# Value products of attention in three pieces, copied out a group later, and result rows moved on VectorE

### What is the reference?

```python
# first layer, x is (8, 512, 256)
xn = layernorm(x)
q, k, v = moveaxis((xn @ w_qkv.T).reshape(b, t, 3, 16, 16), 2, 0)
scores = einsum('bqhd,bkhd->bhqk', q, k) * SCALE + causal_bias
out = einsum('bhqk,bkhd->bqhd', softmax(scores), v)
s = out.reshape(b, t, 256) @ w_out.T
g = silu(ffn(xn))
x = x + s * g
# second layer
xn = layernorm(x)
s = hyena(xn)            # short filter, convolution by rfft, gate, projection
g = silu(mixture(xn))    # 20 experts, the 2 best of each row
x = x + s * g            # the result rows
```

### What does the change do?

The value products of a group come in three pieces: the first two key tiles after unit 1, the third after unit 5 and before the fourth head's turned scores, the fourth after them. In the round that has no scores left (s = NG + 1) they stay whole. The second head's turned scores come one unit later. ScalarE copies a group's values out at the begin of the next group's exponentials instead of after two heads. In the last stage VectorE computes the result rows of the turn before ahead of the low half of `v`, in turns 1 to 6.

```diff
@@ TensorE @@
-                def values(b, g):
+                def values(b, g, tiles):
-                    at_least(pe, S["ot_sb"], NG * b + g)
-                    if g == 0:
-                        at_least(pe, S["lg_in"], b)
-                    pe.wait_ge(S["exped"], 48 * b + 12 * (g + 1))
-                    pe.wait_ge(S["masked"], 16 * b + 4 * (g + 1))
-                    for kt in range(NT):
+                    if 0 in tiles:
+                        at_least(pe, S["ot_sb"], NG * b + g)
+                        if g == 0:
+                            at_least(pe, S["lg_in"], b)
+                        pe.wait_ge(S["exped"], 48 * b + 12 * (g + 1))
+                        pe.wait_ge(S["masked"], 16 * b + 4 * (g + 1))
+                    for kt in tiles:
                         for j in range(GH):
                             last = pe.matmul(PS[32 * j:32 * j + 32, 7, P * kt:T], V[:, kt, GH * g + j, :],
                                              PT[:, g % 2, j, COL[kt]:COL[kt] + T - P * kt],
-                                             start=kt == 0, stop=kt == NT - 1)
-                    last.then_inc(S["pv"], 1)
+                                             start=kt == 0, stop=kt == NT - 1, skip_group_check=True)
+                    if NT - 1 in tiles:
+                        last.then_inc(S["pv"], 1)
...
+                TURNED_AT = (1, 3, 4, 5)
+                VALUES_AT = {1: (0, 1), 5: (2,)}
...
-                            if u == 1 and 2 <= s:
-                                values(b, s - 2)
+                            if s == NG + 1 and u == 1:
+                                values(b, s - 2, range(NT))
+                            elif 2 <= s <= NG and u in VALUES_AT:
+                                values(b, s - 2, VALUES_AT[u])
...
-                            if s <= NG and u in (1, 2, 4, 5):
-                                transposed_scores(b, s - 1, (1, 2, 4, 5).index(u))
+                            if s <= NG and u in TURNED_AT:
+                                transposed_scores(b, s - 1, TURNED_AT.index(u))
+                            if 2 <= s <= NG and u == NU - 1:
+                                values(b, s - 2, (3,))
@@ ScalarE @@
                     for s in range(1, NG + 2):
+                        if s >= 3:
+                            keep_heads(b, s - 3)
...
-                        for j in range(GH):
-                            if s <= NG:
+                        if s <= NG:
+                            for j in range(GH):
                                 exps(b, s - 1, j)
-                            if j == 1 and s >= 2:
-                                keep_heads(b, s - 2)
+                        if s == NG + 1:
+                            keep_heads(b, NG - 1)
@@ VectorE, last stage @@
                     if not last:
                         short_filter(dve, b + 1)
                         split_z_low(dve, b, 1)
+                        if b > 0:
+                            result_rows(dve, b - 1)
                         split_v_low(dve, b + 1)
                         gated(dve, b)
                     else:
                         split_z_low(dve, b, 1)
-                    if b > 0:
                         result_rows(dve, b - 1)
                     second_choice(dve, b)
```

### What did one profiled run look like?

One profiled execution on the slowest core, in us unless ns is written; L12 is line 12 of the kernel. 1 busy time (PEld: TensorE's weight loads), 2 busy tenths in 40 slices (PEclk: granted clock), 3 DMA queues, 4 the chain that ended last, 5 costly groups with the idle time before them and its releaser, 6 DMA issues. The chain is left out here.

```text
span 1103.8 us, 19164 instructions
## 1 busy us (share of the span) xinstructions
PE 978.5 (89%) x5936; PEld 746.5 (68%) x5936; DVE 717.7 (65%) x1459; ACT 480.2 (44%) x887; POOL 408.9 (37%) x610
## 2 busy tenths in 40 slices
PE   1889999999999999999999999966599989999995
PEld 1765776676686686686586676645366768888884
DVE  7556465576676666666667456546266338999997
ACT  2434544544635635534545543453122334444441
POOL 6203312522522532441441452263000044778860
PEclk9978997998998998998999996997899999999998
DMA  4863944542642733634534540087467743334421
GB/s 172 160 149 61 172 155 60 108 162 44 113 148 53 116 131 81 90 123 115 77 97 135 82 125 29 2 288 274 129 202 215 217 174 100 110 123 131 131 80 38
DMA packets 87596, 137.23 MB, mean 124 GB/s; under 512 B 9907, under 2 KB 63347, under 8 KB 85364
## 3 DMA queue, kind: packets, MB, share of 16 engines
q1 hardware_dynamic: 69188, 101.40, 37.5%
q0 software_dynamic: 6144, 16.79, 4.9%
q10 hardware_dynamic: 12208, 18.35, 4.7%
HBM read 79.88 MB, written 55.57 MB: 123 GB/s over the span
## 5 line engine op out<-in xcount | busy, mean ns | idle before, releaser
L1449 DVE TENSOR_REDUCE Mneg<-PS 128x2 f32<-128x1024 f32 (+2 forms) x192 | 195.6, 1043 | 103.8 <-PE PS L961 103.6
L1210 ACT ACTIVATE PT<-PS 128x512 f32<-128x512 f32 (+1 forms) x384 | 170.0, 537 | 165.6 <-PE PS L985 165.2
L1698 POOL TENSOR_TENSOR idle_p<-neghalf 128x1 f32<-128x1 f32 x128 | 25.1, 196 | 353.7 <-ACT PT L1210 353.7
L985 PE MATMUL PS<-qs,ks 96*128 96x512 f32 (+3 forms) x512 | 140.8, 388 | 12.2 <-ACT PT L1210 5.7
L957 PE MATMUL PS<-ks,qs 96*128 96x256 f32 (+3 forms) x512 | 132.8, 371 | 0.8 <-DVE Mneg L1449 0.8
L985 PEld LDWEIGHTS PS<-qs,ks 96*128 96x128 f32 x512 | 96.9, 210 | 42.1 <-ACT PT L1210 25.7
L785 PE MATMUL PS<-xnT,Wgu 128*128 128x512 f32 x384 | 104.5, 414 | 4.0 <-ACT V L1155 2.4
L1871 PE MATMUL PS<-Wes,xbT 128*128 x336 | 97.3, 397 | 3.8 <-issue 2.1
L1704 POOL TENSOR_SCALAR_AFFINE_SELECT PT<-PT 128x256 f32<-128x256 f32 x256 | 99.7, 413 | 0.0
L957 PEld LDWEIGHTS PS<-ks,qs 96*128 96x128 f32 x512 | 86.8, 218 | 11.1 <-issue 7.6
L785 PEld LDWEIGHTS PS<-xnT,Wgu 128*128 128x128 f32 x384 | 71.0, 194 | 23.5 <-DVE h L1392 2.9
(11 more groups left out here) (227 smaller groups left out, 1760.3 us busy)
## 6 DMA issues: line engine op xcount, KB each, us to landing
qs<-qk_parts SPq DMA_DIRECT2D x96, 128.0 KB
ks<-qk_parts SPq DMA_DIRECT2D x96, 128.0 KB
xb<-slots_in SPq DMA_DIRECT2D x84, 128.0 KB, 2.3
slots_out<-yb ACTq DMA_DIRECT2D x28, 384.0 KB, 3.2
qk_parts<-qhl SPq DMA_DIRECT2D x16, 512.0 KB, 3.1
qk_parts<-khl SPq DMA_DIRECT2D x16, 512.0 KB, 2.6
xn2T_parts<-xn2T SPq DMA_DIRECT2D x8, 1024.0 KB, 4.9
xT<-xn2T_parts ACTq DMA_DIRECT2D x7, 1024.0 KB, 4.9
```

Source lines behind the costliest of these rows:

```text
L985: last = pe.matmul(PS[:, 4 + n, col:col + T - P * kt], ks[:, hd, P * kt:P * kt + P], qs[:, hd, P * kt:T], start=True, stop=True)
L1210: act.activation(PT[:, g % 2, j, 512 * n:512 * n + width], PS[:, 4 + n, 0:width], ACT.Exp, scale=SCALE).then_inc(S["exped"], 1)
L1449: dve.tensor_reduce(out=Mneg[:, 0, qt, heads[0]:heads[-1] + 1], in_=all_of, op=ALU.max, axis=AX.X, negate=True).then_inc(S["maxed"], 1)
```

### How fast was the old version?

| what | value |
|---|---|
| median of three runs | 1112.41 us (1111.92 to 1112.5) |
| the profiled execution's own time | 1105.52 us |
| its span in the profile | 1103.8 us |
| TensorE matmul (PE) busy | 978.5 us, 89% |
| VectorE (DVE) busy | 717.7 us, 65% |
| ScalarE (ACT) busy | 480.2 us, 44% |
| GpSimd (POOL) busy | 408.9 us, 37% |
| mean granted TensorE clock, share of full speed | 0.935 |

### What happened to the run time?

New time over old: 0.985, so faster.

The changed kernel took 1096.21 us (median of four runs, 1093.8 to 1097.86) against 1112.45 us before: a ratio of 0.985, 95% interval 0.9827 to 0.9873, so 16.2 us faster, about twice the 8 us forecast. The two profiled executions lie closer together than the medians (1105.52 us before, 1095.18 us after).

A forecast was written before the change was run, and what follows sets the result against it. TensorE was taken to set the pace in attention and VectorE in the result stage. Gains of 5.6 us and 2.4 us summed to 8 us, giving 1104.4 us, range 1096 to 1112.

The forecast's parts named there:

- 5.6 from attention: Attention groups: about 1.5 us hidden waits per sequence, perhaps half surviving as 0.7 us, times 8 sequences, 5.6 us.
- 2.4 from the result rows: Last stage: result rows moved into VectorE's 1.10 us idle before v's low half gain 0.4 us in six turns, 2.4 us.
- The hidden waits in the turned scores: Second and fourth heads: products stretch awaiting the previous head's exponentials; about 0.3 us less each, groups two and three, some 0.3 last.
- the rows' DMA: Before the next group's first head: shorter first values leave maxima rows less time to arrive, so perhaps half the gain survives.
- The strongest way to the other side: Each group's first products wait 0.4 us for copy-out or rows, 10 us over 24 groups: 1120 us; chance of slower 0.12.

### Why was the prediction right in direction, near in its own part by luck, and wrong in the sum?

**The forecast was 8 us faster, 5.6 from attention and 2.4 from the result rows; 16.2 us were measured. The main cause of the difference is a term that the sum did not have: TensorE's clock.** This is the step that failed: the forecast added up waits and work and put a change of the clock at nothing, without a reason, though the kernel before ran at a mean clock of 0.935. What is left of the change when the clock is equal is near the forecast: with added products that keep the clock up in the thin stretches of all sequences, both kernels ran at a mean granted clock of 0.976, and the change was worth 9.5 us (1079.0 against 1069.52 us). That the measured 1096.21 us still lies just inside the stated range of 1096 to 1112 is luck.

**How the clock enters.** The records show the clock at 0.50 or 1.00, that is 1.2 or 2.4 GHz. In most sequences of both kernels it fell a few us behind the first group's maxima, after a thin stretch in which TensorE had waited 0.49 us, done small routing products and waited 0.39 us, and it stayed at half for some 10 to 17 us. In the changed kernel a sequence at 1.00 took 81.28 us and one at 0.90 took 87.86 us: 6.6 us for about 17.6 us at half clock (0.10 of 87.86 us, twice), 0.37 us per us. The runs say the same: among 54 runs of eight kernels, each compared with its own kernel's mean, 10 us more at half clock went with 4.1 us more time. The kernel before ran from 1103.69 us at a mean clock of 0.940 to 1118.23 us at 0.924. The Trainium skill, "TensorE: Matmul & The Clock Gate", Part 1, "The HAM clock gate", also has these two levels and says that activity frees the clock; the traces agree, and the added products show it. The same part of the Trainium skill puts the ramp penalty at under 1% of a typical kernel span, where it speaks of the slow matmuls at a kernel's start. For falls in the midst of a kernel that figure does not serve: with products added in its thin stretches this kernel was 3.0% faster (ratio 0.9697).

**How much of the 16.2 us that is.** Four runs of the changed kernel had a mean clock of 0.936 and a mean time of 1096.0 us; twenty later runs of the kernel before, on two chips, had 0.932 and 1110.2 us. At the slope above the 10 us less at half clock (140 against 150) are 4 us, and 10 us are left. The other 2 of the 16.2 us are the distance between these twenty runs and the four that stood beside the result (1112.45 us), whose clock is not on record. The chip itself matters little: at an equal clock the runs of the kernel before on the two chips agree within 0.1 us. Done alike, the pair with products added in the middle sequences (17.1 us apart, clock 0.954 and 0.964 on average) leaves 6 us, and the pair with all sequences filled 8 to 9 us. The profiled pair, 10.3 us apart with 6 us less at half clock, leaves 8. So the change's own part is estimated at 6 to 10 us. The other 6 to 10 of the 16.2 us are not its work: 4 come with the clock by this estimate, 2 with the slower runs beside the result, and the rest is as uncertain as the own part. How uneven the clock is shows in the profiled pair: two neighbouring sequences of the changed kernel without a fall (81.28 us each) stand against 89.69 and 85.35 us before, 12.5 us in these two alone, and three later ones with longer falls gave part of it back. Whether the changed order by itself meets fewer falls is not shown: its 0.936 lies within the 0.924 to 0.940 of the twenty runs before, and nothing isolated it. Only with the six products added in each middle sequence did all its runs have the higher clock (0.959 to 0.972 against 0.952 to 0.955). That the place of the thin stretch matters, and not the amount of work, is shown by the same six products at a dense place, with which the kernel before slowed to 1127.01 us.

**The hidden waits in the turned scores: right about the mechanism, wrong about where it pays.** The forecast was that the turned scores stretch while they wait for the exponentials of the head before, and that more work between the heads would hide this. The second head's turned scores went from 1.14 to 0.87 us and the 0.58 us of idle ahead of the last one vanished, as forecast. But the forecast let half of 1.5 us survive in every sequence; five of the six middle ones kept 0.2 to 0.3 us each at full clock. The forecast blamed the rows' DMA for the rest, and this was wrong: TensorE's wait for it did not grow (5.7 us in total before, 4.4 after). VectorE takes the rest back. It still has the six maxima of each group to do, and in the last group of a sequence its chain of routing, statistics of the next rows, a power on GpSimd and the ranks ends with `next_row`, for which TensorE waits ahead of its next gate product:

The end of this chain in the changed kernel's timeline, VectorE alone:

```profile
273.54 1.92 DVE L1375 TENSOR_SCALAR xn<-xin,mv,rstd 128x256 f32<-128x256 f32 x4 [1.21 <-POOL rstd L1693]
...
276.35 0.17 DVE L621 TENSOR_TENSOR next_row<-next_row,PS 128x20 f32<-128x20 f32 x1
```

TensorE's wait for it was 0.2 us before and is 1.19 us after, in five sequences. With products added in the middle sequences, at full clock, it took 9.84 us before and 10.13 us after from the last group's maxima rows to this gate product, so TensorE gave back in this wait what it had won ahead of them. The sixth middle sequence has no such wait, and it gained 1.0 us. A group in between did gain, 10.46 us before and 9.68 us after at full clock, partly because the value pieces now fill the 0.70 us in which TensorE had waited for the last maxima; the forecast had not seen that wait. The last sequence has no gate product that waits for `next_row` and no next rows to normalize: with the clock held up in it, it gained 2.97 us from its first maxima rows to its heads, of which 1.95 us came at full clock in both kernels; in the rest the clock was also higher (1.00 against 0.90). So by the traces the own part of attention came to 5 to 6 us, near the 5.6 forecast, but by luck: five sequences gave a third of what was forecast for them, and the first, sixth and last more.

**The result rows: mis-sized by the trace.** The forecast was that VectorE would fill its idle with them and begin the next filter 0.4 us earlier in each of six turns, 2.4 us. The next filter does begin 0.43 us earlier (8.60 instead of 9.03 us behind the low half of `Zs`), but 0.29 us are lost on the way to the next one, and the turn went from 26.04 to 25.90 us, 1.1 us in the six turns by the trace. The runs do not settle it: with the result rows moved alone the ratio was 0.9995 (0.9965 to 1.0025), no difference, but at an equal clock this kernel was 2.6 us faster, give or take 1. What takes the 0.29 us back was not isolated.

**The strongest way to the other side did not happen.** The copy-out at the next group's begin and the rows' DMA were to hold up each group's first products by 0.4 us, over all groups 10 us. No such wait of TensorE appears: the 0.39 us for the rows come once a sequence, as before, and the copy-out runs where ScalarE has nothing else to do (in one group it ended at 256.76 us, the next value products began at 257.31 and the next exponentials at 259.49).

**What stays open.** The traces place 6 to 7 us of the change's own part: 0.2 to 0.3 in each of five middle sequences and 1.0 in the sixth, 1.1 in the result turns and about 2 in the last sequence, and in the first an estimated 1 to 1.7, since it has no pair of traces at an equal full clock. The runs at equal clock give 6 to 10. Up to 4 us are not placed; with four runs a kernel and a spread of several us, they may be scatter.

### What carries over to other kernels?

Before a change to the order of products is priced, look at the granted clock of every repetition of the stage: where repetitions of the same work differ by 4 to 8 us with the clock, a median of a few runs says little about a change worth 0.2 us in each. A thin stretch can be cured for itself: a few products whose results nobody uses, put where TensorE waits anyway, brought 3.0% here, more than the whole change. And when the bounding engine gets faster, follow the next engine's chain to the next place where the two meet; if the bounding engine already waits there, be it 0.2 us, most of what it gained on the way ends there.

### What did the hardware show that was not expected?

Adding instructions to the busiest engine made the kernel faster: 36 added products of 512 columns in six sequences took it from 1109.93 to 1094.52 us. A fall of the clock came at the same place of each sequence four times in a row before (85.16 to 85.35 us each), while in the changed kernel it skipped two sequences and hit the next three. And the mean clock explains nearly all of the spread between runs of one kernel: over twenty runs of the kernel before, time and mean clock had a correlation of -0.96.
